# Turning the tokens of a routing group tile by tile, with short matmuls behind each tile in place of eight long ones ahead of the group

### Which function is being tuned?

```python
xn = layernorm(x)
x = x + gnn(xn, src, dst) + attention(xn)
# the mixture of experts, t = layernorm(x)
logits = t @ router_w.T                        # 3125 x 8
rw, re = top_k(softmax(logits), 2);  rw = rw / rw.sum(-1)
out = t
for e in range(8):
    h = gelu(t @ w1[e] + b1[e])
    out = out + combine[:, e:e+1] * (h @ w2[e] + b2[e])
x = x + out
```

### What does the change do?

The transposes of a group no longer wait for all of its normalised tiles; tile j's two transposes wait for that tile alone. Behind each tile but the fourth and the last stands one matmul of 256 columns on zeros, into a part of a PSUM bank that nobody reads. The eight matmuls of 512 columns ahead of the group are gone; the wait beside them was the same as the first one of transpose_tokens. In groups of five tiles the semaphore t3_ready is raised after the fourth tile too, so that the copy of the first four can start without the fifth.

```diff
+        def turned_to(g):
+            return sum(2 if hi - lo == J else 1 for lo, hi in ROUT[:g])
+
...
-                act.wait_ge(t3_ready, g + 1)
+                act.wait_ge(t3_ready, turned_to(g) + 1)
                 for k, ps in enumerate((m0, m1)):
                     nc.scalar.copy(tkT[:, g % 2, k, 0:wide], ps[:, 0:wide]).then_inc(tkT_done, 1)
                 if n == J:
+                    act.wait_ge(t3_ready, turned_to(g + 1))
                     nc.scalar.copy(tkT[:, g % 2, :, 4 * TP:5 * TP], h0[:, 0:CB].rearrange("p (k n) -> p k n", k=2)
                                    ).then_inc(tkT_done, 1)
...
-                pe.wait_ge(tk_done, hi)
                 for j in range(hi - lo):
+                    pe.wait_ge(tk_done, lo + j + 1)
                     for k in range(2):
                         ps = (m0, m1)[k][:, j * TP:(j + 1) * TP] if j < 4 else h0[:, k * TP:(k + 1) * TP]
                         last = nc.tensor.transpose(ps, xb[:, lo + j, k * P:(k + 1) * P], ident[0:TP, 0:TP])
-                last.then_inc(t3_ready, 1)
+                    if j in (3, hi - lo - 1):
+                        last.then_inc(t3_ready, 1)
+                    else:
+                        nc.tensor.matmul(h0[:, P * 2:P * 4], ones16[:], zeros[:, 0:P * 2], start=True, stop=True)
...
                 if g + 1 < NR:
-                    pe.wait_ge(tkT_done, copies_to(g + 1))
-                    keep_clock(m0, 8)
                     transpose_tokens(g + 1)
                 positions(g)
```

### What does the profiler show before the change?

How to read it: one execution, slowest core, us unless ns; L and a number is a source line. 1 busy time by engine, 2 the same in 40 slices (tenths; PEclk the granted TensorE clock), 3 DMA queues, 4 the chain that set the end, 5 groups by cost and what they waited for, 6 DMA issues and landing times.

```text
span 478.0 us, 9967 instructions
## 1 busy us (share of the span) xinstructions
PE 435.7 (91%) x3245; PEld 324.2 (68%) x3254; DVE 312.7 (65%) x860; ACT 283.2 (59%) x630; POOL 175.2 (37%) x236
## 2 busy tenths in 40 slices
PE   1899899989999999999998989877899999999990
PEld 0687687866666666555665656553899999889890
DVE  3687959867777777777751787638466666666660
ACT  1657554766767767677772686751676776444440
POOL 5045686454111111111110014455244454544442
PEclk9899999999999999999999979787999999999996
DMA  8827111936789799877776001112466565566640
GB/s 213 182 63 239 41 27 25 331 70 122 119 161 161 150 181 184 183 145 138 142 122 123 1 25 58 57 67 90 115 196 193 175 186 160 152 190 171 186 132 2
DMA packets 111458, 63.05 MB, mean 132 GB/s; under 512 B 87753, under 2 KB 101970, under 8 KB 111406
## 3 DMA queue, kind: packets, MB, share of 16 engines
q1 hardware_dynamic: 104222, 47.11, 44.3%
q0 software_dynamic: 6368, 14.44, 8.9%
q10 hardware_dynamic: 816, 0.85, 0.7%
HBM read 22.96 MB, written 21.44 MB: 93 GB/s over the span
## 4 chain that ended last, share of the span: by engine, by line
PE 71%; DMA 7%; DVE 6%; ACT 6%; issue 3%; POOL 2%; SPq 1%; another core or an unknown queue 1%; POOLq 0%; DVEq 0%; ACTq 0%
PE bank L1300 12%; PE bank L1505 10%; PE bank L1516 10%; PE bank L1251 9%; PE bank L1331 4%; PE bank L1218 4%; PE bank L1227 4%; DMA region_a<-region_a 3%; PE bank L1494 3%; PE bank L1234 3%; DMA rows<-in_x 2%; PE bank L1194 2%; PE bank L1448 2%; PE bank L1311 2%; ACT rows L683 1%
## 5 line engine op out<-in xcount | busy, mean ns | idle before, releaser
L636 ACT CAST region_a<-bank 128x500 bf16<-128x500 f32 (+1 forms) x175 | 112.1, 667 | 46.2 <-PE bank L1251 42.0
L1300 PE MATMUL bank<-region_a,region_z 125*64 125x500 bf16 (+1 forms) x525 | 69.8, 361 | 2.5 <-DMA region_a<-region_a 2.5
L1251 PEld LDWEIGHTS bank<-region_a 128*128 128x128 bf16 x625 | 41.2, 101 | 42.7 <-issue 31.0
L1251 PE MATMUL bank<-region_a 128*128 128x125 bf16 x625 | 64.8, 220 | 1.7 <-ACT region_a L636 1.4
L1505 PE MATMUL bank<-region_a,region_c 128*128 128x128 f32 x496 | 65.8, 275 | 0.3 <-issue 0.3
L1516 PE MATMUL bank<-region_c,region_a 128*128 128x256 f32 x248 | 63.7, 379 | 0.0
L1505 PEld LDWEIGHTS bank<-region_a,region_c 128*128 128x128 f32 x496 | 60.2, 191 | 0.9 <-issue 0.5
L725 ACT ACTIVATE region_a<-bank,region_c 128x128 f32<-128x128 f32 x124 | 38.9, 365 | 33.7 <-PE bank L1505 33.2
L530 POOL COPY wide<-den 125x256 f32<-125x256 f32 x25 | 12.9, 514 | 119.5 <-DVE den L948 119.5
L1163 DVE COPY region_c<-region_w 128x1026 f32 x62 | 43.2, 697 | 16.2 <-issue 15.3
L572 POOL DMA_INDIRECT xs_next<-region_a x31 | 31.4, 1014 | 43.2 <-DVE region_a L1174 42.5
(11 more groups left out here) (219 smaller groups left out, 756.1 us busy)
## 6 DMA issues: line engine op xcount, KB each, us to landing
region_a<-xs_next SPq DMA_DIRECT2D x31, 259.0 KB
region_w<-in_w SPq DMA_DIRECT2D x4, 1024.0 KB, 9.7
region_a<-xs SPq DMA_DIRECT2D x31, 131.0 KB
rows<-in_x SPq DMA_DIRECT2D x5, 560.0 KB
xs_next<-null SPq DMA_DIRECT2D x8, 259.0 KB, 2.7
xs_next<-null SPq DMA_DIRECT2D x1, 1554.0 KB, 10.7
xs<-null SPq DMA_DIRECT2D x8, 131.0 KB, 2.3
xs<-null SPq DMA_DIRECT2D x1, 786.0 KB, 7.2
```

The costliest lines, as they stand in the source:

```text
L636: nc.scalar.copy(to, count_bank(n)[:, 0:w * TP].rearrange("p (c t u) -> p c t u", c=w, t=NT)).then_inc(adj_done, 1)
L1251: last = nc.tensor.matmul(count_bank(n)[:, (c - lo) * TP:(c - lo + 1) * TP], loh[:, t % 2, c, :], koh[:, t % 2, c, 0:TP], start=True, stop ...
L1300: last = nc.tensor.matmul(block_out(b), zparts[:, t, part, :], adjT[0:TP, t % 2, lo:hi, 0:TP], start=False, stop=False, skip_group_check=True)
```

### How long did it take before?

| what | value |
|---|---|
| time, median of 3 runs | 474.47 us |
| the profiled execution: its own time, and its span | 479.72 us, 478.0 us |
| TensorE matmul, busy | 435.7 us, 91% |
| VectorE, busy | 312.7 us, 65% |
| ScalarE, busy | 283.2 us, 59% |
| GpSimd, busy | 175.2 us, 37% |
| mean granted TensorE clock | 0.962 of full speed |

### Did it help?

The kernel now needs 0.69% less time.

| | kernel before | with the change |
|---|---|---|
| time, median of 18 runs each, taken side by side | 476.82 us (471.94 to 478.89) | 473.17 us (467.94 to 476.59) |
| ratio, with its 95% interval | | 0.9931 (0.9906 to 0.9957) |
| span of the profiled execution | 478.0 us | 471.5 us |

The change saves 0.69%, some 3.3 us (2.0 to 4.5). The ratio is taken over the executions in the fast state, which leaves out four of the 18 with the change, so it is not the quotient of the two medians. A second series gave 0.9955 (0.9921 to 0.9989), some 2.1 us. The kernel before took 476.82 us beside the change, 2.35 us more than the 474.47 us of the three runs that the prediction started from (they are among the 18); in three later series its median was 475.13, 474.65 and 474.31 us.

What follows compares the result with a forecast made beforehand. The prediction took ScalarE's chain through six routing groups to bound the kernel where the change acts. Two gaps gave 6.3 us, less 0.8 us for the clock: 5.5 us saved from 474.47 us, so 469.0 us, between 464 and 473.

Steps and rivals of the forecast that it cites:

- ScalarE sets the pace of routing: Six routing groups follow one another along ScalarE; TensorE sets the pace only where the transposes come later.
- the two gaps: ScalarE's idle time ahead of the copies of groups 2 and 4: each copy about 3 us earlier, 6.3 us in all.
- The loss to the clock: Logits, last graph layer and transposes slower at half clock, TensorE some half a microsecond late in two groups: 0.8 us off.
- Two waits left out of the sum: Groups 3 and 5: waits of 2.05 and 2.56 us, no known releaser, left standing; up to 4.6 us more if from transposes.
- everything behind routing shift with ScalarE's chain: Everything behind routing, the expert stage included, was to shift with routing's end; no size of its own.
- The chance of 0.58 on more than 1%: Chance given to faster by over 1%; within 1% got 0.37, slower by over 1% got 0.05.
- The feared loss: Without long matmuls all routing and the expert stage's start run at half clock: about 477 us; slower by over 1% 0.05.

### Why was the prediction wrong in size, and what made the gain?

**What was foreseen and held.** The forecast was that ScalarE sets the pace of routing, that its copies of the turned tokens wait behind eight long matmuls and ten transposes on TensorE, and that taking those matmuls out of the way ends the waits. The change does save time, 0.69% (0.43% to 0.94%), and the copy of group 4, which waited 3.12 us in the first profile of the kernel before and 1.55 us in the two others, waits for nothing in all three profiles of the change.

**The step that failed: the size of the two gaps, read from one profile.** Two gaps of some 3.1 us each, ahead of the copies of groups 2 and 4, made 6.3 us, less 0.8 us for a slower clock, 5.5 us. Two more profiles of the unedited kernel, and one in which only a later stage was edited, show the same two waits as 1.97 and 1.55, 3.56 and 1.55, and 1.98 and 1.55 us: 3.5 to 5.1 us in place of 6.3. The stretch from the copy of group 1 to that of group 5 is 40.35 us in the profile that was read, and 32.66, 34.24 and 32.66 us in the others. With the change it is 30.87, 30.83 and 29.74 us. Against the two shorter profiles that is 1.8 to 2.9 us, against the middle one 3.4 to 4.5 us, and the times put the gain at 3.3 us in one series and 2.1 us in another.

**The loss to the clock was set too low.** 0.8 us was taken off for transposes that come late at half clock. In two profiles of the change the copies still wait 1.90 and 1.92 us for them, in the third 0.35 us.

**Two waits left out of the sum were waits for TensorE too.** Ahead of the copies of groups 3 and 5 the prediction saw waits with no known releaser, some 4.6 us, and let them stand as something the change does not touch. The trace's semaphore events name the releaser: both copies start 0.07 to 0.08 us behind the semaphore that the transposes raise (298.88 and 318.60 us), and it was raised 1.84 and 2.92 us after the recorded end of the last transpose. In the ten other profiles of this study, and at the other groups of this one, it comes 0.01 us after. So they came from the transposes, but only in that one execution, and they are no part of what the change usually saves.

**The gain was credited to one half of the change.** The forecast priced the removal of the long matmuls and gave the turning tile by tile no term. With the removal alone the kernel took 474.75 us, a ratio of 1.0004 (0.9972 to 1.0036): TensorE stood idle until the last tile was normalised and then turned ten halves of tiles at half clock in 2.32 us, while ScalarE had 1.5 us of work left, so that three copies waited 1.03 us each, 3.09 us in all against 3.82 us in the second profile of the kernel before. With the turning tile by tile alone, behind the long matmuls, it took 474.41 us, 0.9993 (0.9959 to 1.0027), with 3.89 us of waits. With both, and without the short matmuls, it took 472.14 us, 0.9952 (0.9918 to 0.9987), with no wait ahead of any of the four copies. So the main cause of the gain is that the transposes can now run while ScalarE normalises, out of its way even at half clock; it needs the early start and the free queue together. In the first two profiles of the change this succeeds at groups 4 and 5, where no copy waits; at groups 2 and 3 TensorE comes late from the work ahead, starts 0.3 and 0.1 us before the last tile is normalised, and the copies wait 0.8 and 1.1 us. Between the removal alone and both together the ratio falls by 0.0052, and the two intervals combined leave 0.0005 to 0.0099. For the other half alone the times do not separate it from both, and the waits in the trace carry that verdict.

**How the gain reaches the experts: over GpSimd.** The prediction had everything behind routing shift with ScalarE's chain. In all eleven profiles the experts' first layer begins 7.1 to 7.6 us after the start of GpSimd's last scatter of routed rows, and in nine of them the chain of waits runs through these scatters (in the first of the kernel before and the third of the change it runs through VectorE's table of chunks). In the second profile of the kernel before (L1194 the long matmuls, L1437 the transposes of group 4, L1460 the counting of group 3's places, which stands behind them on TensorE, L559 the scatter):

```profile
300.66 2.72 PE bank L1194 x7
303.37 1.70 PE bank L1437 x10
305.08 0.38 PE bank L1460 x5
...
307.01 0.97 POOL xs L559
...
323.07 2.56 DMA xs<-rows,slot_i
```

So the long matmuls held up not only the copy but also the places of the group ahead, which GpSimd waits for. From the copy of group 1 to the start of the last scatter it takes 44.18 and 45.77 us in the second and third profile of the kernel before, 43.59 us with the removal alone, 44.03 us with the turning tile by tile alone, 42.62, 42.62 and 41.77 us with the change, and 41.37 us with the change less its short matmuls. In the first two profiles of the change the last 18 scatters follow one another every 1.27 us without a break (301.20 to 322.83 in the first); there, a still earlier copy of group 4 or 5 would not make the last one earlier. That is read from the trace; no run took work from GpSimd.

**The short matmuls, which the forecast hardly priced, do nothing that shows in the time.** The change with them is 0.9955, without them 0.9952, on the same chip. In the stretch the granted clock was 0.73 to 0.81 with them and 0.79 without, so they do not hold it up there; over whole executions it was 0.961 on average with them and 0.956 without, and the time was the same. Between transposes at half clock each takes 0.21 us of TensorE.

**The absolute time.** 473.17 us lies 0.17 us above the range of 464 to 473, since the kernel before itself took 476.82 us beside it and not the 474.47 us of the three runs that the forecast started from. Taken as a saving, 3.3 us of the forecast 5.5 came. Of the 4.2 us between the forecast 469.0 us and the 473.17 us measured, 2.35 us are the higher start and the rest is the size of the saving (3.65 us by the medians). The chance of 0.58 on more than 1% was too high for the same reason as the sum: the profile that it was read from was the longest in this stretch of the four.

**The feared loss.** The strongest way to a slower kernel was a clock that falls once the long matmuls are gone. It fell, from a mean of 0.83 to 0.90 of full speed in the stretch in four profiles with the old routing to 0.73 to 0.81 in four with the new one, and the kernel still got faster: the copies of groups 4 and 5 do not wait, and GpSimd's last scatter starts at most 42.6 us behind the copy of group 1, where it was at least 44.2 us before. By the Trainium skill ("TensorE: Matmul & The Clock Gate", Part 1: The HAM clock gate) back-to-back matmuls of 512 columns start 426.7 ns apart at the low level and 215.7 ns at the high one. The trace agrees: in the third profile of the kernel before eight of them took 3.39 and 1.73 us from their start to that of the next work, 424 and 216 ns each, at a granted clock of 0.50 and 1.00.

**What stays open.** Why TensorE raised its semaphores 1.84 and 2.92 us late in the first profile of the kernel before, and how often that occurs, was not found; the one that VectorE waited for came 2.07 us late the second time, and it was let go together with ScalarE (318.71 and 318.67 us). Whether the expert stage starts at full clock more often with the change is open too: it did in one of three profiles of the kernel before and in two of three of the change, and it makes some 2 us (141.1 to 141.5 against 143.0 to 143.7 us).

### What carries over to other kernels?

Matmuls that only keep the clock up cost where another engine waits for what stands behind them; when they go, start the work behind them earlier too, because it may now run at half clock and take back what was freed. Look for every engine that waits behind them: here ScalarE did for its copies, and GpSimd for the places of the group ahead. A gap that depends on a clock that rises and falls is read from several profiles of the same kernel before it becomes a term of a sum: here one stretch of an unedited kernel took 32.66, 34.24 and 40.35 us. And price both halves of a change that does two things: here neither alone gained anything that the times show.

### What was not expected of the hardware?

- Executions of one kernel differ in their mean granted clock, and in time with it. In one series of the kernel before, the three executions at 0.979 took 470.94, 471.16 and 472.69 us, the three at 0.965 to 0.968 took 476.43, 477.06 and 477.36 us. The Trainium skill ("TensorE: Matmul & The Clock Gate", Part 1) has it that what the gate looks at does not start over with a kernel and that the number of slow matmuls varies between runs; the differing mean clocks agree with the second, and no run here shows the first.
- A lower mean clock isn't a slower kernel: in the second series, on one chip, the change ran at 0.961 on average and at a median of 472.41 us, the kernel before at 0.973 and 474.31 us.
- ScalarE pays two table loads in each group, one for the square root and one for the exponent, of 1.28 us each and 2.56 us together, of the 6.15 us that it works from one copy to the next. The Trainium skill ("ScalarE: Activation LUTs", What ACT_TABLE_LOAD costs) gives 1283 ns for the load, which the trace shows, and a further drain of about 1380 ns, which it does not: in the second profile of the kernel before the load starts at 284.88, 0.02 us behind the last normalising, and the exponent at 286.17, 0.01 us behind the load. The measurement decides.
- TensorE can signal later than a matmul's record ends: in one of eleven profiles its semaphore came 1.84 and 2.92 us after the recorded end of the last transpose, and otherwise 0.01 us after. A wait without a releaser in the chain can be such a signal; the semaphore's own times tell.
